# Six chained layers on one core: a fourth stack slot and column-strip gates in the attention stages, and engine-by-engine waits in place of four stage barriers

### What is the reference?

```python
x = x + linear_attn(norm(x))            # softmax features, 16 heads of 16
x = x + cross_attn(norm(x), ctx, ctx)   # below
x = x + low_rank_ffn(norm(x))           # 256 -> 64 -> 1024 -> gelu -> 64 -> 256
x = x + causal_linear_attn(norm(x))     # elu+1 features, 64 wide
x = x + gated_attn(norm(x), ctx, ctx)   # below
x = x + moe_ffn(norm(x))                # top 2 of 14 experts, width 512

def cross_attn(q, k, v):                # 16 heads of 16
    scores = where(tril, qh @ kh.T * scale, 0.0)   # masked scores count as 0, not as -inf
    return softmax(scores) @ vh

def gated_attn(q, k, v):                # 8 heads of 32
    gates = concat([q, k, v]) @ [igate_w, fgate_w].T + b       # 16 gate rows per batch
    F = cumsum(log_sigmoid(fg));  log_D = F_i - F_j + ig_j (causal)
    C = (q @ k.T * scale) * exp(log_D - rowmax(log_D))
    h = C @ v / (max(|sum C|, exp(-rowmax)) + eps)
    return headwise_norm(h) * norm_w
```

### What does the change do?

Cross-attention's ring gets four slots. The stack transfers wait part by part instead of for the last part, the query parts of GpSimd move from slot 4 of the next batch to slot 15, and the second batch's query projection and the first batch's value projection are put ahead of the first slot. The barriers after the first four stages go; in their place each engine waits for the semaphores of the stage before where it reuses a bank, a buffer or `x`, and the buffers are laid out so that the others don't meet. The fifth barrier stays. GpSimd clears the first two stages' semaphores together, after its part of the third stage. In gated attention the norm is applied by ScalarE instead of VectorE (with a shift that GpSimd computes), in the order 0, 4, 1, 5, ...; the gate matmuls have 32 columns of weights each, in four strips of the bank, and the centred values of the last two batches move behind the first decays.

```diff
@@ -193,7 +196,7 @@
         self.s_xn = c.sem(name + "_ln_xn")
-        self.ahead = 0
+        self.ahead, self.order = 0, None
@@ -214,6 +217,9 @@
+    def tile_order(self, b):
+        return self.order[b] if self.order else b
+
@@ -224,7 +230,7 @@
             for t in range(NT):
-                last = ch.mark(dve.bn_stats(self.stats[:, par, t, :], tile_of(x, b, t)))
+                last = ch.mark(dve.bn_stats(self.stats[:, par, t, :], tile_of(x, self.tile_order(b), t)))
             dve.wait_ge(self.s_chain, last)
@@ -280,12 +286,33 @@
-    def __init__(self, c, name):
...
+    def __init__(self, c, name, order=None, led=False):
...
+        self.order, self.led = order, led
...
+    def is_done(self, b):
+        return not self.led and super().is_done(b)
...
+    def vector_ahead(self, dve, x, parts):
+        self.ahead, n = 0, self.ahead
+        phase = self.statistics(dve, x)
+        for b in range(n if 0 in parts else 0):
+            phase(b, b % 2)
+        self.ahead = n
...
+    def scalar_ahead(self, act, x):
+        self.ahead, n = 0, self.ahead
+        phase = self.scalar(act, x, None)
+        for b in range(n):
+            phase(b, b % 2)
+        self.ahead = n
...
+            if self.is_done(b):
+                return
@@ -293,16 +320,15 @@
         def phase(b, par):
+            if self.is_done(b):
+                return
             act.wait_ge(self.s_rstd, b + 1)
...
             for t in range(NT):
-                ins = act.activation(self.xn[:, par, t, :], x[:, b * NT + t, :], ACT.Identity,
+                ins = act.activation(self.xn[:, par, t, :], tile_of(x, self.tile_order(b), t).squeeze(1), ACT.Identity,
                                      bias=self.shift[:, par, t:t + 1], scale=self.rstd[:, par, t:t + 1])
...
-
-    def is_done(self, b):
-        return False
@@ -673,8 +699,8 @@
                      then={(copy_kq, NB - 1): [(k_1, 0)],
-                           (copy_o, NB - 2): [(k_2, 0), (norm, 0), (k_1, 1), (turned, 0), (norm, 1), (k_2, 1), (q_1, 0)],
-                           (copy_o, NB - 1): [(q_2, 0), (turned, 1)]})
+                           (copy_o, NB - 2): [(k_2, 0), (norm, 0), (k_1, 1), (turned, 0), (k_2, 1), (q_1, 0)],
+                           (copy_o, NB - 1): [(q_2, 0), (norm, 1), (turned, 1)]})
@@ -773,7 +799,7 @@
                      then={(take_out, NB - 2): [(turned,), (stats, 0)], (take_state, NB - 1): [(k_rest, 0)],
-                           (take_out, NB - 1): [(stats, 1)], (norm_out, NB - 1): [(k_rest, 1)],
+                           (take_out, NB - 1): [(k_rest, 1)], (norm_out, NB - 1): [(stats, 1)],
                            (add_y, NB - 2): [(q_rest, 0)]})
@@ -796,7 +822,7 @@
             if isinstance(b, int) and b == 2:
-                ones_under_k((1, 2), s_bo, b + 1)
+                ones_under_k((1, 2, 3), s_bo, b + 1)
@@ -805,7 +831,9 @@
                      then={(norm_o, NB - 2): [(lead_norm, 0), (k_3, 0)],
-                           (norm_o, NB - 1): [(lead_norm, 1), (k_3, 1), (q_3, 0)]})
+                           (norm_o, NB - 1): [(k_3, 1), (q_3, 0), (lead_norm, 1)]})
+
+    c.last["la"] = s_add
@@ -838,9 +866,9 @@
     LEAD = H + 6
-    RING = 3
+    RING = 4
     FIRST, LAST = -LEAD, NB * H + 14
-    LED_K, LED_Q = 2, 1
+    LED_K, LED_Q, LED_V = 2, 2, 1
@@ -848,7 +876,7 @@
     c.new_stage()
-    ln = ScaledNorm(c, "ca")
+    ln = ScaledNorm(c, "ca", led=True)
     mx = c.take([P, 2, NT, H])
@@ -860,7 +888,8 @@
     y = c.take([P, NT, D])
-    c.work.used = max(c.work.used, before)
+    c.work.reach(before)
+    c.beyond = c.work.used
     ln.shift = c.take([P, 2, NT])
@@ -913,22 +942,23 @@
-    def stack(sp, b, dst, src, s_parts, part_of):
-        sp.wait_ge(s_parts, b + 1)
-        wait(sp, s_st, (b - RING + 1) * H)
+    def stack(sp, b, dst, src, part_of, s_part):
         for r, part in enumerate(part_of):
+            sp.wait_ge(s_part[part], b + 1)
+            wait(sp, s_st, (b - RING + 1) * H)
             sp.dma_start(dst[r * HD:(r + 1) * HD, b % RING], src[:, b % 2, part, :]).then_inc(s_stack[b % RING], 16)
...
     def stack_k(sp, b):
-        stack(sp, b, k6, kp, s_kp, K_PART)
+        sp.wait_ge(s_kp, b + 1)
+        stack(sp, b, k6, kp, K_PART, (s_k1, s_k2, s_kp))
...
     def stack_q(sp, b):
-        stack(sp, b, q6, qp, s_qp, Q_PART)
+        stack(sp, b, q6, qp, Q_PART, (s_q1, s_q2, s_qp))
...
     def sync(sp):
-        for b in range(LED_Q, NB):
-            if b >= LED_K:
-                stack_k(sp, b)
+        stack_q(sp, 1)
+        for b in range(LED_K, NB):
+            stack_k(sp, b)
             stack_q(sp, b)
@@ -1034,6 +1064,7 @@
                 pe.wait_ge(s_v32, b + 1)
+                wait_once(pe, b, c.last["la"], NB)
                 wait(pe, s_sum[0], b)
@@ -1048,6 +1079,8 @@
+        project_q(1)
+        project_v(0)
         for at, b, n in slots():
@@ -1055,7 +1088,7 @@
                 values(b - 1, 3)
-            if n == 3 and present(b + 1):
+            if n == 3 and LED_V <= b + 1 < NB:
                 project_v(b + 1)
@@ -1072,6 +1105,12 @@
+        pe.wait_ge(s_mx, NB * H)
+        pe.wait_ge(s_exp, NB * H)
+        pe.wait_ge(s_later, NB)
+
+    c.last["ca"], c.last["ca_banks"] = s_add, s_sum
+
@@ -1133,12 +1172,15 @@
+        part_1(act, 1, bank_a, qp, s_q, s_q1)
+        part_2(act, 1, qr, qp, s_qr, s_q2)
+        copy_v(0)
         for at, b, n in slots():
...
                 copy_o(b - 1, 1)
-            if n == 3 and present(b + 1):
+            if n == 3 and LED_V <= b + 1 < NB:
                 copy_v(b + 1)
@@ -1247,6 +1289,7 @@
+        rest(dve, 1, bank_a, qp, qr, s_q1, s_qp, s_qr)
         for at, b, n in slots():
@@ -1305,9 +1348,8 @@
+        part_3(pool, 1, qr, qp, s_q2, s_qp)
         for at, b, n in slots():
-            if n == 4 and LED_Q <= b + 2 < NB:
-                part_3(pool, b + 2, qr, qp, s_q2, s_qp)
             if n == 5 and b == NB:
@@ -1318,6 +1360,8 @@
                 add_y(b - 1)
+            if n == 15 and LED_Q <= b + 3 < NB:
+                part_3(pool, b + 3, qr, qp, s_q2, s_qp)
@@ -1368,6 +1412,7 @@
     ln = LayerNorm(c, "lf")
+    c.work.reach(c.beyond)
     xnT = c.take([P, 2, NC, S])
@@ -1410,6 +1455,8 @@
             pe.wait_ge(s_gelu, (b + 1) * NF)
+            for half in range(2):
+                wait_once(pe, b, c.last["ca_banks"][half], NB)
             wait(pe, s_qT, b)
@@ -1453,7 +1500,7 @@
         def first(b, par):
-            wait_x(dve, w, b)
+            dve.wait_ge(c.last["ca"], b + 1)
             statistics(b, par)
@@ -1537,6 +1585,7 @@
             pe.wait_ge(s_swap[par], 32 + 16 * (b - par))
+            wait_once(pe, b, c.last["lf"], NB)
             wait(pe, s_masked, b)
@@ -1594,6 +1643,8 @@
         over_batches(act, [(0, copy_x), (0, features), (2, copy_n)], depth=4)
+        if c.next_norm is not None:
+            c.next_norm.scalar_ahead(act, x)
@@ -1661,7 +1714,11 @@
     c.new_stage()
-    ln = LayerNorm(c, "ga")
+    IN_PAIRS = [b for pair in range(NB // 2) for b in (pair, pair + NB // 2)]
+    ln = ScaledNorm(c, "ga", order=IN_PAIRS)
+    DT_RING, CT_RING = 4, 8
+    dt = c.take([P, DT_RING, 3 * P])
+    ct = c.take([P, CT_RING, 3 * P])
     xnT = c.take([P, NC, NB * S])
@@ -1674,13 +1731,11 @@
     v32 = c.take([P, TT, H, HD])
-    DT_RING, CT_RING = 4, 8
-    dt = c.take([P, DT_RING, 3 * P])
-    ct = c.take([P, CT_RING, 3 * P])
     oT = c.take([P, QUADS, S])
...
     sq = c.take([P, NT * H, HD])
+    ln.shift = c.take([P, 2, NT])
@@ -1706,19 +1761,29 @@
-        for b in range(NB):
-            pe.wait_ge(ln.s_xn, b + 1)
-            wait(pe, s_xnT, b - 1)
-            turn_over(pe, ident, ln.xn[:, b % 2], b_turn[b % 2], s_xT)
-            lo = WIN - H * b
-            wait_once(pe, b, s_zero, 2)
+        def turn(i):
+            pe.wait_ge(ln.s_xn, i + 1)
+            wait(pe, s_xnT, i - 1)
+            turn_over(pe, ident, ln.xn[:, i % 2], b_turn[i % 2], s_xT)
+
+        def gate_columns(pair, weights, src):
             for n in range(NC):
-                pe.matmul(b_gates[:, 0:S], w.gates[:, NC + n, lo:lo + P], c.ctxT[:, n, b * S:(b + 1) * S],
-                          start=(b == 0 and n == 0), stop=False, skip_group_check=True)
-            pe.wait_ge(s_xnT, b + 1)
-            for n in range(NC):
-                ins = pe.matmul(b_gates[:, 0:S], w.gates[:, n, lo:lo + P], xnT[:, n, b * S:(b + 1) * S],
-                                start=False, stop=(b == NB - 1 and n == NC - 1), skip_group_check=True)
+                for k in range(2):
+                    for b in (pair, pair + NB // 2):
+                        lo = WIN + k * G - H * pair
+                        row = k * G + b // 4 * 32
+                        first, last = weights and pair == 0 and n == 0, not weights and pair == NB // 2 - 1 and n == NC - 1
+                        ins = pe.matmul(b_gates[row:row + 32, 0:S], w.gates[:, weights + n, lo:lo + 32],
```

(109 more changed lines are left out.)

### Where does the old version spend its time?

How to read it: one execution, slowest core, us unless ns; L and a number is a source line. 1 busy time by engine, 2 the same in 40 slices (tenths; PEclk the granted TensorE clock), 3 DMA queues, 4 the chain that set the end, 5 groups by cost and what they waited for, 6 DMA issues and landing times.

```text
span 836.3 us, 16216 instructions
## 1 busy us (share of the span) xinstructions
PE 658.6 (79%) x4781; PEld 517.1 (62%) x4782; DVE 487.9 (58%) x1648; ACT 341.5 (41%) x858; POOL 278.5 (33%) x354
## 2 busy tenths in 40 slices
PE   4879884888888796898887877763657999999960
PEld 2566673666666563565765744443656999999950
DVE  4687873766566553353676447775583555555536
ACT  1343451355455454554321466653302443444420
POOL 4452221223222233232103003445103555555535
PEclk9899997899899898899998999995556999999985
DMA  8400026655565600600110000003941212212217
GB/s 277 97 1 1 0 35 79 83 65 67 59 78 77 78 5 2 250 1 1 26 25 1 1 2 2 2 1 107 376 162 32 68 59 70 61 60 64 62 49 263
DMA packets 52635, 57.40 MB, mean 69 GB/s; under 512 B 10105, under 2 KB 46398, under 8 KB 52448
## 3 DMA queue, kind: packets, MB, share of 16 engines
q1 hardware_dynamic: 45312, 44.28, 24.3%
q0 software_dynamic: 5088, 10.30, 4.2%
q10 hardware_dynamic: 2176, 2.10, 0.7%
HBM read 34.44 MB, written 10.09 MB: 53 GB/s over the span
## 4 chain that ended last, share of the span: by engine, by line
PE 43%; DVE 10%; issue 9%; DMA 7%; SPq 5%; POOL 5%; ACT 2%; POOLq 1%; DVEq 0%; ACTq 0%
PE bank L2228 10%; PE bank L2238 9%; DMA work<-work 5%; SPq L920 5%; POOL work L2025 3%; PE bank L1046 2%; DVE work L1948 2%; PE bank L1408 2%; PE bank L1780 2%; PE bank L2206 2%; PE bank L327 1%; PE bank L2183 1%; PE bank L2218 1%; PE bank L955 1%; PE bank L1416 1%
## 5 line engine op out<-in xcount | busy, mean ns | idle before, releaser
L2285 ACT ACTIVATE work<-bank,early 128x128 f32<-128x128 f32 x180 | 51.5, 369 | 94.8 <-PE bank L2228 94.8
L2228 PE MATMUL bank<-early 128*128 128x128 f32 x720 | 88.9, 277 | 0.0
L2238 PE MATMUL bank<-work 128*128 x360 | 85.1, 380 | 0.7 <-ACT work L2285 0.7
L2228 PEld LDWEIGHTS bank<-early 128*128 128x128 f32 x720 | 85.3, 194 | 0.1
L1127 ACT ACTIVATE work<-bank 128x384 f32<-128x384 f32 x128 | 59.5, 490 | 51.3 <-PE bank L1031 50.9
L1222 DVE CUSTOM_DVE_ANT_0 work<-bank,causal 128x128 f32<-128x128 f32 x128 | 36.5, 285 | 67.1 <-PE bank L1015 54.8
L2449 POOL DMA_INDIRECT results<-work x45 | 50.5, 1123 | 63.6 <-DVE work L2413 63.6
L2238 PEld LDWEIGHTS bank<-work 128*128 128x128 f32 x360 | 65.0, 190 | 8.0 <-issue 0.9
L265 POOL TENSOR_TENSOR work<-work,minus_half 128x2 f32<-128x2 f32 x34 | 24.0, 706 | 125.3 <-DVE work L234 125.3
L2440 POOL DMA_INDIRECT early<-normalised,work x45 | 44.4, 987 | 59.7 <-DVE work L2394 40.0
L327 PE MATMUL bank<-ident,work 128*128 128x128 f32 x224 | 38.1, 297 | 24.9 <-DVE work L246 7.6
(11 more groups left out here) (325 smaller groups left out, 1638.8 us busy)
## 6 DMA issues: line engine op xcount, KB each, us to landing
work<-work SPq DMA_DIRECT2D x96, 128.0 KB, 5.4
work<-in_L_ffn_w SPq DMA_DIRECT2D x2, 3584.0 KB, 29.4
work<-in_L_ffn_w SPq DMA_DIRECT2D x1, 5120.0 KB, 16.4
work<-results SPq DMA_DIRECT2D x16, 256.0 KB, 5.7
early<-in_ctx_T SPq DMA_DIRECT2D x2, 1024.0 KB, 11.0
work<-in_L_ffn_w SPq DMA_DIRECT2D x1, 2048.0 KB, 11.0
normalised<-early ACTq DMA_DIRECT2D x8, 256.0 KB, 6.4
out<-x SPq DMA_DIRECT2D x8, 256.0 KB, 2.2
```

The lines of the kernel that those rows point to most:

```text
L2228: ins = pe.matmul(b_h[par][:, f * P:(f + 1) * P], b_.w1s[:, par, n, f * P:(f + 1) * P], b_.xsT[:, par, n, :], start=(n == 0), stop=(n == N ...
L2238: ins = pe.matmul(b_o[par][:, 0:D], b_.hT[:, par, f, :], w2[:, bass.ds(e, 1), f, :].rearrange("p a d -> p (a d)"), start=(f == 0), stop=(f ...
L2285: ins = act.activation(b_.hT[:, par, f, :], banks[2 + par][:, f * P:(f + 1) * P], ACT.Gelu, bias=b_.b1T[:, bass.ds(e, 1), f])
```

### How fast was the old version?

| | us |
|---|---|
| measured time, median of 3 (lowest, highest) | 841.72 (837.07, 845.41) |
| profiled execution, its own time | 838.31 |
| profiled execution, its span | 836.3 |
| TensorE busy in the span | 658.6 (79%) |
| VectorE busy | 487.9 (58%) |
| ScalarE busy | 341.5 (41%) |
| GpSimd busy | 278.5 (33%) |
| cross-attention, TensorE's first to last matmul | 137.2 to 327.4 |
| low-rank FFN | 333.2 to 393.1 |
| causal linear attention | 395.1 to 442.1 |
| gated attention | 446.3 to about 580 |

### What was predicted before the run?

The prediction took TensorE to set the pace, losing time in waits. Its terms, 6 (entry) + 6 (fourth slot) + 9 (barriers' idle time) + 5 (slow clock) + 4 (gated head) = 30 us off 841.7, gave 812 us, range 802 to 824.

### Faster or slower?

Run time went down by 4.0%.

The changed kernel takes 806.12 us (median of 4, 803.78 to 811.18) against 842.75 us for the kernel before on the same chip: a ratio of 0.9595, 95% interval 0.9548 to 0.9641. The profiled execution took 803.78 us, with a span of 801.9 us.

The account below looks back on a forecast made before the run.

Parts of the forecast that it names:

- Step 1: Entry to cross-attention: two projections run inside TensorE's 8.30 us wait for the first stack's transfer, saving 6 us.
- Step 2: Cross-attention: the fourth ring slot brings each stack forward by about 1.3 us, 6 us over five batches.
- The prediction's opening: Where the change acts, TensorE sets the pace, and what it loses are waits.
- Step 3: Stage boundaries without barriers: 9 of 11.9 us idle time saved, plus 5 us for TensorE running slowly behind the pauses.
- way to the other side: GpSimd becomes the late engine: gate norms 2 us late each, semaphore clearing 5 us, projections 8 us; about 847 us.
- Step 4: Gated attention's head: overlapping gate matmul strips save about 2 us, two batches of centred values leaving the path about 2 us.

### Why was the prediction right in sum, and where its steps missed?

The forecast was 812 us from 841.7, 30 us less, by five terms. The kernel took 806.12 us against 842.75, 36.6 us less, or 34.4 us by the profiled spans. The direction and the range held, and every term had its sign right. That the sum came out near is in part luck: for the entry to cross-attention, the fourth slot, the barriers and gated attention's head it had 6, 6, 14 and 4 us, and the two profiles show 2.5, 11.0, 11.9 and 8.2 us. Two terms were too large and two too small.

**Main cause.** TensorE waits less: for the barriers between stages, with the slow clock behind them, and for the stacks of queries and keys. Between the two profiles the barriers give 11.9 us and the fourth stack slot 11.0 us. Taken out of the changed kernel one at a time, the barriers weigh most. With the four barriers put back it took 829.58 us, 23.5 us more, against 10.3 us with three slots. With the one barrier ahead of the low-rank stage put back it took 821.89 us, 15.8 us more. In its profile 5.0 us of that is the wider gap at the boundary and 6.6 us is the low-rank stage itself, 63.0 us for 56.4; some 4.6 us stand in later stages, where the code is the same, and no run shows that they belong to the barrier. At that boundary TensorE stood idle for 5.71 us, and behind the pause its granted clock was 0.50 (1.2 GHz) over a stretch of 17 us, where it issued 50 instructions for 96 at the full clock in the changed kernel. The Trainium skill, "TensorE: Matmul & The Clock Gate", section "HAM oscillation — how this bites in real kernels", describes the same: a wait between bursts of matmuls sends the engine back to the slow clock, so that the next burst starts slow. This trace agrees.

The second part is the fourth stack slot. With three slots in the changed kernel the time was 816.45 us, 10.3 us more, and five stacks landed in 116.3 us in place of 105.6 us.

**Step 1, entry to cross-attention: 6 us predicted, 3 us found.** The step held that the two projections, moved ahead of the first scores, fit into TensorE's wait of 8.30 us for a transfer. They did, but with their own round trips they fill all of it. TensorE waited 2.24 us ahead of a transpose, 0.78 us for ScalarE's copy and 1.41 us for VectorE's residual. So the first scores came 10.86 us after the start of the linear stage's last output, as late as before (10.74 us); the 1.2 us by which they came later in the span had arisen almost wholly ahead of that output. The 2.24 us are new: before, this transpose followed the last output without a wait, and now its norm stands behind the last copy on ScalarE and waits for GpSimd's part of that norm. With the projections back between the scores, the first scores came 0.8 us earlier and the third stack landed 3.8 us later behind them, which makes 3.0 us for the move. What was mis-sized is the moved work with its waits, counted by its matmuls alone.

**Step 2, the fourth slot: 6 us predicted, 11 us found.** The mechanism was right. The stack starts when GpSimd's last K part is ready, and the twelve issues and the landing stay on the path: from first issue to landing 15.3 us before and 15.2 us after, on average. (The prediction's opening, that TensorE sets the pace wherever the change acts, does not hold here: between 130 and 285 us SyncE's issues and the transfers are 57% of the chain that ended last in the kernel before.) The size was read from one batch, in which the ring held the stack for 1.3 us after the K part was ready. Over the five batches it was 2.0, 1.3, 2.4, 1.3 and 1.3 us, 1.65 us on average. The K part itself came 6.3 us after the previous landing before and 5.95 us after. Together with the 0.2 us that issue and landing lost, that makes 2.2 us a batch, 11 us in all. Why two batches were held longer is open. The granted clock over their spans from landing to landing was 0.93 and 0.87, and 0.99 and 1.00 in two of the others, but the last batch had 0.87 and was held for 1.3 us too.

Yet this part alone does not shorten the kernel by 11 us. The kernel before with a ring of four and nothing else took 839.17 us, 0.5% less. Five landings took 11.8 us less there, and its low-rank stage 3.0 us more: behind the barrier the clock was 0.50 in the first 12 us and 0.82 in the next 14, where the kernel before was back at 1.00 after the first 10 us. Nothing in the record ties the longer slow clock to the ring: the low-rank stage took 61.9, 63.0, 64.3 and 64.9 us in the four profiles with a barrier ahead of it, whatever else they held. The rest it lost in stretches whose code is the same in both, and why those came out longer is open.

**Step 3, the barriers: 9 us of idle time and 5 us of clock predicted, 11.9 us found between the two profiles.** At the second boundary the trace gives 5.5 us. The low-rank stage gives 5.6 us, of which 1.6 us are the third boundary at its end (2.00 us of idle time became 0.44) and 4.0 us the slow clock that is gone. But TensorE then waited 2.31 us in the causal stage, where it had waited 0.69 us. GpSimd clears the semaphores of two stages there, from 369.5 to 374.9 us, while ScalarE waits for constants that GpSimd sets next. This is the danger that the prediction named as its way to the other side; it cost about 2 us and not 5. The wait of 4.14 us ahead of gated attention became 2.67 us, now the latency of the first norm. The causal stage and its end together give 0.9 us.

The term was also treated as a fixed sum, and it isn't one. Barriers put back into the changed kernel cost 23.5 us. There the moved projections stand behind the first barrier (3.77 us of waiting for SyncE in place of 0.78), and the slow clock behind the second pause lasts longer than in the kernel before (low-rank stage 64.3 us, before 61.9). That run also kept the clearing of two stages in one piece, now behind a barrier, so it prices more than the old barriers.

**Step 4, gated attention's head: 4 us predicted, 8.2 us found.** The step held that the strips save 2 us and two batches of centred values that leave the path another 2. Up to the first centred values the head took 23.0 us before and 16.6 us after, and from there to the first decays 11.5 and 9.7 us.

The second difference, 1.9 us, is the values, near the 2 us of the prediction: one group of 3.73 us between the gate sums and the scan became one of 1.05 us. They did not leave TensorE's path for good. They now stand behind the first decays, for 1.95 us, and at the first turned output, 14 to 15 us later, 7.2 of the 8.2 us are left.

The first difference, 6.4 us, has two parts, which the run with 128-column gate matmuls separates: it took 20.6 us up to the centred values. Against the changed kernel's 16.6 us, that makes 4.0 us for the strips, at most, as its clock was also slow for longer; 2.6 us of it stand at full clock. Against the 23.0 us of the kernel before, with the clock at 0.50 for about as long, it makes 2.4 us for the norm on ScalarE, the batches in pairs and the order of GpSimd's work, which the prediction put at nothing. These three were not separated by a run.

A group of four 128-column matmuls takes 1.89 us, the eight strips that replace it 1.07 us, 1.77 times as fast. At 1.89 / 4 = 0.47 us each the eight would take 3.8 us one after another, by this estimate, so they overlap 3.5 times. The Trainium skill, "TensorE: Matmul & The Clock Gate", section "Measured speedup vs the span model", gives 2.38 times for three column tiles of 32 columns with 512 columns streamed. This trace shows such an overlap too, with four strips of float32 and 256 columns streamed.

**What the measured parts add up to.** Taken singly out of the changed kernel, barriers, ring, strips and projections are worth 23.5, 10.3, 4.7 and 4.9 us, 43.4 us together, more than the 36.6 us of all. By the ratios to the kernel before on the same chip they are 2.9, 1.6, 0.8 and 0.8%, some 6% together, against 4.05% for all. They overlap through the clock and through where the projections stand, and single differences of under 5 us are near the scatter of the runs.

### What carries over to other kernels?

A barrier costs its idle time and what the engine's clock does behind it: look at the granted clock of the 10 to 20 us behind each pause before pricing it. Read a wait that repeats in every batch from all batches, not from one, and don't take a gain in one stretch for a gain of the whole: the ring alone took 11.8 us from its own stretch and 0.5% from the time. Work moved into a wait must be priced with its round trips to the other engines. Housekeeping such as clearing semaphores should be placed where no other engine waits for what follows it; here it stood ahead of constants that ScalarE needed, and no run tried another place.

### What was not expected of the hardware?

- Clearing semaphores from GpSimd is serial and slow enough to see: one each 0.06 to 0.07 us, 5.3 us for two stages' worth. TensorE's wait at that place grew from 0.69 to 2.31 us.
- After a pause of 5.7 us the granted clock stayed at 0.50 for 17 us at least, though TensorE was busy for 14.15 of them (83%). The low-rank stage without the gaps at its two ends took 55.9 us in the changed kernel, 59.9 us in the kernel before and 62.3 to 62.9 us in the other three profiles with a barrier ahead of it, so the slow clock behind the same pause cost 4.0 to 7.0 us.
- The clock differs between executions of the same code. At the entry to cross-attention, with the same waits of 2.2, 0.8 and 1.4 us, the two projections ran at the full clock in the changed kernel (1.97 and 2.00 us) and at half of it in the run with 128-column gates (3.75 and 3.46 us), which differs only in a later stage.
- SyncE's issues are a resource of their own: transfers of 128 KB are issued about 0.65 us apart, so the last of a batch's twelve starts 7.6 us after the first, and it lands 7.6 us after its start; together these are 15.2 of each batch's 21.1 us.
